# A new order of the work inside each attention step, and one multiply moved from VectorE to GpSimd

## The chip, the cores and the metric

The kernel runs on one core of a Trainium2 chip. The metric is the device time of one execution in microseconds. Before the change the median of three runs is 933.6 us (932.96 to 934.84).

## The reference

One layer of a small language model: a token lookup, causal attention whose output is fed back as queries twice, and a mixture of experts without any nonlinearity.

```python
h = take(W, x)                                # x: [2, 1024] tokens, W: [50257, 256]
n = layernorm(h)
q, k, v = split(n @ Wqkv.T + b)               # 16 heads of 16
ctx = q
for _ in range(3):                            # the same k, v each time
    scores = einsum('bthd,bshd->bhts', ctx, k * 16 ** -0.5) + causal_mask
    ctx = einsum('bhts,bshd->bthd', softmax(scores), v)
h = h + ctx @ out_w.T + out_b
mid = einsum('amh,ehn->aemn', layernorm(h), w1)   # 8 experts, all of them
h = h + einsum('aemn,enh->amh', mid, w2)          # so the sum over e of w1[e] @ w2[e] is one matrix
```

All inputs and outputs are float32.

## The kernel before

**Three parts.** Up to about 190 us the kernel gathers the tokens, projects queries, keys and values, and multiplies the experts' weights into one matrix. Then come the attention steps, to about 895 us; the output projection and the experts' product follow. The change is about the attention steps.

**Steps.** Two batches times four groups of four heads make 8 groups, and with three rounds (`ROUNDS`) there are 24 steps, numbered 0 to 23; a step takes one group through one round over all 1024 tokens. Steps 0 to 7 are the first round. To keep float32 accuracy in bfloat16 matmuls, queries and keys are split into three bfloat16 parts (high, middle, low), stacked in 96 rows. They lie in DRAM (`q_d`, `k_d`) and are loaded two steps ahead.

**What a step computes.** In step n TensorE does three kinds of work:
- *Row scores of step n+1* (`nat`, written A in the order, 38 units, four PSUM banks in rotation): queries by keys, to find each row's maximum. VectorE reduces each unit straight from PSUM (`row_max`, line 803); after nat 11 and nat 37, the last of each half of the tokens (T = 0 and T = 1), `finish_max` (line 810) makes the negated maxima. GpSimd splits them into three parts (`parts`), TensorE turns them (`max`), ScalarE copies them to `mrow` (line 659), and SyncE copies them with three small DMAs into rows 96 to 98 of the stacked queries (`max_to_stack`, line 426).
- *Key scores of step n* (`st(quad, chunk)`, written B, 40 units): keys by queries plus those three rows, so that the maximum is already subtracted. ScalarE takes the exponential (line 671), GpSimd zeroes the masked half of diagonal blocks (line 568). The first key score of each half, st(0,0) for T = 0 and st(4,0) for T = 1, waits on `max_in[T]` for those DMAs to have landed.
- *Value products* (`pv`, written V, 12 units, float32): exponentials by values and a column of ones, which gives the denominators. A step starts with the last two of the step before (pv -2 and -1).

**The context.** When a half is summed, VectorE turns it out of PSUM (`copy`, line 818), takes the reciprocal of the denominators (line 823) and multiplies (`ctx`, line 831). In steps 1 to 16 the context of the step before is split for its next round: ScalarE rounds it (`hi`), GpSimd subtracts (`rest`, line 573), ScalarE rounds (`mid`), GpSimd subtracts again (`low`), and VectorE turns the parts (`qt0`: high and middle, line 843; `qt1`: low, line 838), each time raising `q_rows`. SyncE then writes them to DRAM (line 455). In steps 17 to 23 VectorE turns the finished context at the place of `qt0` instead (`turn_last`, line 851) and SyncE copies it to `xT` (line 436).

**What sets the order.** Each engine runs its own stream in order and waits on semaphores. The string `ORDER` is read by `plan_step` into one list of words, `PLAN`; TensorE, ScalarE, VectorE and GpSimd each walk this list once a step and do what belongs to them at each word. SyncE does not follow `PLAN`: its step is written out by hand (lines 439 to 459):

```python
def step(s, has_ctx, has_split, has_next, has_load=True):
    max_to_stack(s, 1)
    ...
        load(s.add(2))
    ...
    if has_split:
        sp.wait_ge(q_rows, 2 * c.n + 4)
        for a in range(HG):
            sp.dma_start(q_d[at]...[a], qT[32 * a:32 * a + 32])...
    if has_next:
        max_to_stack(s.add(1), 0)
```

`q_rows` starts at 2, and `c` is the step before `s`, so the wait is for both `qt` turns made in step s. In steps 17 to 22 the eight copies of `context_out` stand there instead, behind a wait on `ctx_turned`.

Of the kernel before, what the change touches and what calls it, by code (L numbers as in the profile page):

```python
# [28 lines left out]
ALU = mybir.AluOpType  # L29
# [5 lines left out]
P = 128  # L35
B = 2
S = 1024
D = 256
HD = 16
# [5 lines left out]
BG = B * GROUPS  # L45
STEPS = ROUNDS * BG
# [37 lines left out]
for _q in QUADS:  # L84
# [12 lines left out]

ORDER = """
    A A B B A A B B B A A B max1 V V A  # L100
    B B A copy1 B ctx0 A B A ctx1 B A A B V V
    hi A B B B A A rest B V V copy0 A A B B
    A mid A B A B A B A low parts0 B A B qt0 B
    B A A V V B A A A B qt1 B A B A B
    A B A max0 B A B V V B B A A A B B
    B A A B V V B parts1
"""

# [113 lines left out]
def over_steps(step):  # L223

    for n in range(STEPS):
        step(Step(0, n), has_ctx=n > 0, has_split=0 < n <= STEPS - BG, has_next=n < STEPS - 1)

def layer(nc, x, tok_w, wqkv, bqkv, out_w, out_b, w1, w2, out):
    with ExitStack() as ctx:  # L230
# [53 lines left out]
        cT = sb("cT", [P, 2, 16, 32], F32)  # L284
        rden = sb("rden", [P, 2, 16], F32)
        cn = sb("cn", [P, 16, 2, HD], F32)
# [45 lines left out]
        ctx_turned, den_ready, ctx_ready = sem("ctx_turned"), sem("den_ready"), sem("ctx_ready")  # L332
# [147 lines left out]
        @block.gpsimd  # L480
        def _(pool):
            count = [0]

            def link(ins):

                count[0] += 1
                ins.then_inc(pchain, 1)
                pool.wait_ge(pchain, count[0])

            link(pool.memset(identf[:], 0.0))  # L490
            pool.affine_select(out=identf[:], in_=identf[:], compare_op=ALU.not_equal, fill=1.0,
                               base=0, pattern=[[-1, P]], channel_multiplier=1).then_inc(consts, 1)
            pool.wait_ge(consts, 1)
            pool.tensor_copy(identb[:], identf[:]).then_inc(consts, 1)
            link(pool.memset(mask_l[:], 0.0))

            pool.affine_select(out=mask_l[:], in_=mask_l[:], compare_op=ALU.not_equal, fill=125.0,
                               base=0, pattern=[[-1, P]], channel_multiplier=1).then_inc(consts, 1)
            link(pool.memset(mask_r[:], 0.0))
            pool.affine_select(out=mask_r[:], in_=mask_r[:], compare_op=ALU.is_ge, fill=NEG / 125.0,  # L500
                               base=0, pattern=[[-1, P]], channel_multiplier=1).then_inc(consts, 1)
            pool.memset(vt[:], 1.0).then_inc(consts, 1)
            pool.wait_ge(idx_ready, 1)
            for k in range(NT):
                pool.indirect_dma_start(
                    out=h[:, k, :], out_offset=None, in_=tok_w,
                    in_offset=bass.IndirectOffsetOnAxis(ap=idx[:, k:k + 1], axis=0)).then_inc(gathered[k // 4], 16)

            def load_w1(e):
                if e >= 4:  # L510
                    pool.wait_ge(w_turned, 4 * (e - 1))
                pool.dma_start(w1b[:, e % 2], w1[e].rearrange("(k p) n -> p k n", p=P)).then_inc(w1_loaded[e % 2], 16)

            def load_w2(e):
                if e >= 4:
                    pool.wait_ge(w_mul, e - 1)
                pool.dma_start(w2b[:, e % 2], w2[e].rearrange("(k p) n -> p k n", p=P)).then_inc(w2_loaded[e % 2], 16)

            pool.wait_ge(w_mul, 2)
            for e in range(2, 4):  # L520
                load_w1(e)
                load_w2(e)
            pool.wait_ge(consts, 5)
            for u in range(2):
                pool.memset(kst[KS:KM, u, :], 1.0).then_inc(ones_set, 1)
                pool.wait_ge(ones_set, u + 1)

            pool.wait_ge(hn_ready, 4)
            pool.wait_ge(in_b, 16 * 2)
            pool.tensor_tensor(h[:], h[:], bias_o[:].unsqueeze(1).broadcast_to([P, NT, D]),  # L530
                               ALU.add).then_inc(h_biased, 1)
            pool.wait_ge(h_biased, 1)
            for r in range(4):
                pool.wait_ge(part_out[r], 16 * 8)
            pool.memset(kst[KS:KM, 2, :], 1.0).then_inc(ones_set, 1)
            pool.wait_ge(ones_set, 3)
            load_w1(4)
            for e in range(5, NEXP):
                load_w1(e)
                load_w2(e - 1)  # L540
            load_w2(NEXP - 1)

            def split_max(s, T):

                done = 8 * s.n + 4 * T
                wait_alone(pool, max_neg, 2 * s.n + T + 1, pool_tally)
                if s.n > 0:
                    pool.wait_ge(key_ready, max_unit(s.n - 1, T) + 1)
                pool.tensor_copy(msp[:, T, 0, :], negm[:, T]).then_inc(max_split, 1)
                wait_alone(pool, max_split, done + 1, pool_tally)  # L550
                pool.tensor_tensor(mrest[:, T], negm[:, T], msp[:, T, 0, :], ALU.subtract).then_inc(max_split, 1)
                wait_alone(pool, max_split, done + 2, pool_tally)
                pool.tensor_copy(msp[:, T, 1, :], mrest[:, T]).then_inc(max_split, 1)
                wait_alone(pool, max_split, done + 3, pool_tally)
                pool.tensor_tensor(msp[:, T, 2, :], mrest[:, T], msp[:, T, 1, :], ALU.subtract).then_inc(max_split, 1)

            def step(s, has_ctx, has_split, has_next):
                c = s.add(-1)
                for what, *at in PLAN:
                    if what == "parts" and has_next:  # L560
                        split_max(s.add(1), at[0])
                    if what == "st" and QUADS[at[0]][4] and at[1] == len(head_chunks(QUADS[at[0]][2])[0]) - 1:

                        qd = at[0]
                        pitch = head_chunks(QUADS[qd][2])[1]
                        pool.wait_ge(key_used, exp_unit(s.n, qd) + 1)
                        v = prob[:, qd % PROBS, 0:HG * pitch].rearrange("p (h c) -> p h c", c=pitch)[:, :, 0:P]
                        pool.affine_select(out=v, in_=v, compare_op=ALU.is_ge, fill=0.0, base=0,  # L568
                                           pattern=[[0, HG], [1, P]], channel_multiplier=-1).then_inc(mask_done, 1)
                    if what == "rest" and has_split:  # L570

                        wait_alone(pool, split_act, 2 * c.n + 1, pool_tally)
                        pool.tensor_tensor(crest[:], cn[:], qn[:, 0], ALU.subtract).then_inc(split_pool, 1)
                    if what == "low" and has_split:
                        wait_alone(pool, split_act, 2 * c.n + 2, pool_tally)
                        wait_alone(pool, q_rows, 2 * c.n + 2, pool_tally)
                        pool.tensor_tensor(qn[:, 2], crest[:], qn[:, 1], ALU.subtract).then_inc(split_pool, 1)  # L577

            split_max(Step(0, 0), 0)
            split_max(Step(0, 0), 1)  # L580
            over_steps(step)

        @block.scalar
# [121 lines left out]
        def _(dve):  # L706
# [110 lines left out]
                    dve.wait_ge(ctx_ready, 2 * s.n)  # L817
                dve.transpose(cT[:, T].rearrange("p k c -> p (k c)"), ps[:, PV_BANK, :]).then_inc(pv_copied, 1)  # L818

            def divide(s, T, split):  # L820

                dve.wait_ge(pv_copied, 2 * s.n + T + 1)
                dve.reciprocal(rden[:, T], cT[:, T, :, HD]).then_inc(den_ready, 1)
                dve.wait_ge(den_ready, 2 * s.n + T + 1)
                if T == 0 and split:
                    dve.wait_ge(q_rows, 2 * s.n + 2)
                elif T == 0:
                    dve.wait_ge(q_rows, 2 * (STEPS - BG) + 2)
                    if not (isinstance(s.n, int) and s.n == STEPS - BG):
                        dve.wait_ge(ctx_turned, s.n - (STEPS - BG))  # L830
                dve.tensor_tensor(cn[:, :, T, :], cT[:, T, :, 0:HD], rden[:, T].unsqueeze(2).broadcast_to([P, 16, HD]),  # L831
                                  ALU.mult).then_inc(ctx_ready, 1)

            def turn_parts(s, lo):

# [39 lines left out]
            def step(s, has_ctx, has_split, has_next):  # L875
                for what, *at in PLAN:
# [9 lines left out]
                    if what == "copy" and (at[0] == 0 or has_ctx):  # L886
                        turn_context(s if at[0] == 0 else s.add(-1), at[0])
                    if what == "ctx" and has_ctx:
                        divide(s.add(-1), at[0], has_split)
                    if what == "qt" and has_split:  # L890
                        turn_parts(s.add(-1), at[0])
                    if what == "qt" and at[0] == 0 and has_ctx and not has_split:
# [8 lines left out]
                    w_add(at, at % 2)  # L901
            over_steps(step)
            last_step = Step(0, STEPS - 1)
            divide(last_step, 0, False)
            tail_norm(0)
            turn_context(last_step, 1)
            divide(last_step, 1, False)
            turn_last(last_step)
            tail_norm(1)
            for u in range(TAIL_FIRST, len(TAIL)):  # L910
# [230 lines left out]
```

## Time and profile before

| | |
|---|---|
| median of three runs | 933.6 us |
| the profiled execution | 933.07 us, its span 931.3 us |
| mean granted TensorE clock | 0.974 |
| VectorE, row maxima (line 803) | 912 times, 540.9 us busy |
| ScalarE, exponentials (line 671) | 960 times, 462.3 us busy |
| GpSimd | 251.0 us busy, 27% |

The profile is of one execution; times are in us from the start of the span. Engine names are PE (TensorE matmuls), PEld (its weight loads), DVE (VectorE), ACT (ScalarE), POOL (GpSimd) and SP (SyncE); a trailing q is the engine's own queue, which issues DMAs. A row of a timeline merges like instructions that follow one another: start, length, engine, line, operation, output<-input, how many, and in brackets the idle time of the engine before them and what ended it. Matmuls are pipelined and their ends are modelled, so starts say more than lengths. PEclk is the granted clock as a share of full speed.

### The profile page before, as it was taken

The page shows a single profiled execution, that of the slowest core. Times are in us where ns is not written, and L with a number is a line of the kernel's source. Part 1 is how long each engine was busy: PE and PEld are TensorE (multiplying, and loading weights), DVE is VectorE, ACT ScalarE, POOL GpSimd, SP SyncE. Part 2 cuts the span into 40 slices and gives each one's busy share as a digit, 9 for nine tenths or more (in the row PEclk, how much of TensorE's full clock was granted, in tenths as well). Part 3 has the DMA queues.
Part 4 walks back from the last instruction along what each step waited for, and adds up shares of the span by engine and source line. Part 5 has one row for each costly group of instructions (what it writes and reads, how often), then busy time and mean ns, then how long its engine had stood idle before and what let it go on. Part 6 is the DMA issues. An engine that isn't in the chain of part 4 may idle for free.

```text
span 931.3 us, 17206 instructions
## 1 busy us (share of the span) xinstructions
PE 855.4 (92%) x6146; PEld 429.6 (46%) x6146; DVE 718.3 (77%) x1335; ACT 543.1 (58%) x1152; POOL 251.0 (27%) x460
## 2 busy tenths in 40 slices
PE   2986867999999999999999999999999999999978
PEld 2753655754434444344444444444444344443447
DVE  1288203688899888998889988999888898888436
ACT  3253411156767666776677666766666666666641
POOL 7323210013223332333222332223331122211210
PEclk8998977999999999999999999999999999999989
DMA  8385799144466545765457644676446664450012
GB/s 274 103 261 145 199 223 234 64 58 70 76 109 97 70 82 81 109 93 75 76 87 109 91 69 81 89 109 74 84 77 89 104 76 68 78 91 14 8 26 82
DMA packets 54332, 93.22 MB, mean 100 GB/s; under 512 B 13268, under 2 KB 39144, under 8 KB 51944
## 3 DMA queue, kind: packets, MB, share of 16 engines
q1 hardware_dynamic: 47592, 73.26, 47.1%
q0 software_dynamic: 4032, 14.68, 5.8%
q10 hardware_dynamic: 2624, 4.19, 1.3%
q8 instruction: 49, 0.80, 0.4%
q14 instruction: 35, 0.29, 0.1%
HBM read 70.53 MB, written 18.87 MB: 96 GB/s over the span
## 4 chain that ended last, share of the span: by engine, by line
PE 68%; DVE 14%; ACT 8%; issue 4%; DMA 3%; SPq 2%; POOL 1%; ACTq 0%; POOLq 0%; DVEq 0%
PE ps L1043 20%; PE ps L1012 17%; PE ps L1028 16%; DVE mx L803 8%; PE ps L950 6%; ACT work L671 5%; PE ps L1015 4%; PE ps L1079 3%; DMA work<-in_L_ffn_w 2%; DVE cT L818 2%; PE ps L935 1%; DVE qst L751 1%; ACT qst L622 1%; DVE hn L728 1%; PE ps L992 1%
## 5 line engine op out<-in xcount | busy, mean ns | idle before, releaser
L803 DVE TENSOR_REDUCE mx<-ps 128x1 f32<-128x512 f32 (+3 forms) x912 | 540.9, 649 | 96.6 <-PE ps L1015 55.3
L671 ACT ACTIVATE work<-ps 128x512 f32<-128x512 f32 (+1 forms) x960 | 462.3, 563 | 199.1 <-PE ps L1028 197.9
L1012 PE MATMUL ps<-kst,qst 96*128 96x512 bf16 (+3 forms) x1152 | 315.5, 329 | 7.9 <-DVE mx L803 6.6
L1028 PE MATMUL ps<-qst,kst 99*128 99x512 bf16 (+3 forms) x1152 | 302.5, 327 | 8.0 <-ACT work L671 5.1
L568 POOL TENSOR_SCALAR_AFFINE_SELECT work<-work 128x512 f32<-128x512 f32 x192 | 127.6, 670 | 387.5 <-ACT work L671 387.3
L1043 PE MATMUL ps<-work,vst 128*32 128x512 f32 (+3 forms) x2304 | 215.8, 492 | 0.7 <-POOL work L568 0.7
L1012 PEld LDWEIGHTS ps<-kst,qst 96*128 96x128 bf16 x1152 | 111.4, 97 | 132.9 <-DVE mx L803 86.4
L1028 PEld LDWEIGHTS ps<-qst,kst 99*128 99x128 bf16 x1152 | 100.1, 97 | 149.4 <-issue 54.4
L1015 PE MATMUL ps<-mask_r,mask_l 128*128 128x128 bf16 x768 | 147.9, 219 | 0.0
L1043 PEld LDWEIGHTS ps<-work,vst 128*32 128x32 f32 x2304 | 60.2, 109 | 92.7 <-issue 48.8
L1015 PEld LDWEIGHTS ps<-mask_r,mask_l 128*128 128x128 bf16 x768 | 75.3, 98 | 15.1
L950 PE MATMUL ps<-work 128*128 128x256 f32 x256 | 63.4, 402 | 10.6 <-issue 10.6
L950 PEld LDWEIGHTS ps<-work 128*128 128x128 f32 x256 | 51.0, 204 | 19.4 <-issue 11.5
L596 ACT COPY work<-ps 128x512 f32<-128x512 f32 x32 | 18.1, 587 | 63.1 <-PE ps L935 62.6
L763 DVE TENSOR_TENSOR w<-w,ps 128x512 f32<-128x512 f32 x8 | 5.5, 687 | 47.3 <-PE ps L950 47.3
L992 PE MATMUL ps<-xT,wT 128*128 128x512 f32 x64 | 31.3, 645 | 11.1 <-ACT xT L630 11.1
L818 DVE STREAM_TRANSPOSE cT<-ps 128x512 f32<-128x512 f32 x48 | 33.9, 705 | 4.0 <-PE ps L1043 4.0
L935 PE MATMUL ps<-identf,work 128*128 128x128 f32 x128 | 22.0, 324 | 12.6 <-DMA work<-in_L_ffn_w 7.5
L577 POOL TENSOR_TENSOR qn<-crest,qn 128x512 bf16<-128x512 f32 x16 | 18.5, 1157 | 53.7 <-ACT qn L685 53.7
L859 DVE TENSOR_TENSOR h<-h,ps 128x512 f32<-128x512 f32 x16 | 10.6, 684 | 19.7 <-PE ps L1079 19.6
L992 PEld LDWEIGHTS ps<-xT,wT 128*128 128x128 f32 x64 | 12.9, 207 | 27.6 <-issue 15.2
L682 ACT CAST qn<-cn 128x512 bf16<-128x512 f32 x16 | 9.9, 617 | 26.5 <-DVE cn L831 26.5
(88 smaller groups left out, 467.9 us busy)
## 6 DMA issues: line engine op xcount, KB each, us to landing
qst<-q_parts SPq DMA_DIRECT2D x144, 128.0 KB, 6.8
kst<-k_parts SPq DMA_DIRECT2D x144, 128.0 KB, 7.4
work<-in_L_ffn_w POOLq DMA_DIRECT2D x12, 1024.0 KB, 12.8
vst<-v_ones SPq DMA_DIRECT2D x24, 512.0 KB, 10.9
q_parts<-qT SPq DMA_DIRECT2D x64, 96.0 KB, 2.0
work<-in_L_ffn_w ACTq DMA_DIRECT2D x4, 1024.0 KB, 9.6
v_ones<-vt SPq DMA_DIRECT2D x16, 256.0 KB, 3.6
q_parts<-qst SPq DMA_DIRECT2D x16, 192.0 KB, 2.8
```

Source lines behind the costliest of these rows:

```text
L568: pool.affine_select(out=v, in_=v, compare_op=ALU.is_ge, fill=0.0, base=0, pattern=[[0, HG], [1, P]], channel_multiplier=-1).then_inc(mask ...
L671: act.activation(dst, src, ACT.Exp).then_inc(key_used, 1)
L803: dve.tensor_reduce(mx[:, heads[0]:heads[-1] + 1, i, half], src, AX.X, ALU.max).then_inc(nat_used, 1)
L818: dve.transpose(cT[:, T].rearrange("p k c -> p (k c)"), ps[:, PV_BANK, :]).then_inc(pv_copied, 1)
L935: last = pe.transpose(ps[:, (4 * e + part) % W_RING, at:at + P], w1b[:, r, kc, P * k:P * (k + 1)], identf[:])
L950: last = pe.matmul(ps[:, W_BANK[r], m * D:(m + 1) * D], w1T[:, r, k, m * P:(m + 1) * P], w2b[:, r, k, :], start=(k == 0), stop=(k == 7))
L992: last = pe.matmul(bank, wT[:, kc, a * P:(a + 1) * P], xT[:, kc, 512 * c:512 * c + 512], start=(kc == 0), stop=(kc == 1))
L1012: last = pe.matmul(o, qst[0:KS, s.u, q0:q0 + P], kst[0:KS, s.u, S * a + k0:S * a + k0 + w], start=True, stop=not diag)
L1015: last = pe.matmul(o[:, w - P:w], mask_l[:], mask_r[:], start=False, stop=True)
L1028: last = pe.matmul(ps[:, ST_BANK + unit % ST_RING, x_h * w:(x_h + 1) * w], kst[0:KM, s.u, S * a + P * j:S * a + P * (j + 1)], qst[0:KM, s. ...
L1043: last = pe.matmul(ps[32 * a:32 * a + 32, PV_BANK, off:off + w], vst[:, s.u, j, a, :], prob[:, qd % PROBS, a * pitch:a * pitch + w], start ...
L1079: last = pe.matmul(bank[:, D * r:D * (r + 1)], xT[:, kc, k * P:(k + 1) * P], w[:, kc, :], start=(kc == 0), stop=(kc == 1))
```

## The change

The order string is written anew: the same words, placed differently. As read by `plan_step`, `ctx0` moves to the front of a step; st(0,0) comes before nat 0; the twelve value products, which stood in six pairs, stand in eight groups (pv -2 and -1; 0; 1 to 3; 4; 5; 6; 7; 8 and 9); `hi` comes after pv 3; `rest`, `mid` and `low` move together behind pv 5; `qt0` moves from behind nat 22 to behind nat 27, `qt1` from behind nat 27 to behind nat 37; `max0` comes after pv 7, `copy0` directly before nat 16.

The multiply of the context by the reciprocals leaves `divide` on VectorE and becomes `scale_context` on GpSimd, at the same word `ctx`, with the waits that it had and two more (on `den_ready`, and on GpSimd's own earlier subtraction). After the last step GpSimd runs it twice more.

```diff
--- before.py
+++ after.py
@@ -97,13 +97,13 @@
 
 
 ORDER = """
-    A A B B A A B B B A A B max1 V V A
-    B B A copy1 B ctx0 A B A ctx1 B A A B V V
-    hi A B B B A A rest B V V copy0 A A B B
-    A mid A B A B A B A low parts0 B A B qt0 B
-    B A A V V B A A A B qt1 B A B A B
-    A B A max0 B A B V V B B A A A B B
-    B A A B V V B parts1
+    ctx0 B A A B B A A B A B A V V max1 B
+    A copy1 B A A B B A A B B V B B A A
+    ctx1 B A A B B A B V V V hi B copy0 A B
+    A B A V parts0 B B A B A A B A B A B
+    A V rest mid A low A A B B B V B B qt0 A
+    A A B A B V max0 A B A B B A A A B
+    B A B qt1 V V parts1 B
 """
 
 
@@ -554,9 +554,24 @@
                 wait_alone(pool, max_split, done + 3, pool_tally)
                 pool.tensor_tensor(msp[:, T, 2, :], mrest[:, T], msp[:, T, 1, :], ALU.subtract).then_inc(max_split, 1)
 
+            def scale_context(s, T, split):
+
+                pool.wait_ge(den_ready, 2 * s.n + T + 1)
+                if T == 0 and split and s.n > 0:
+                    pool.wait_ge(q_rows, 2 * s.n + 2)
+                    pool.wait_ge(split_pool, 2 * s.n)
+                if T == 0 and not split:
+                    pool.wait_ge(q_rows, 2 * (STEPS - BG) + 2)
+                    if s.n > STEPS - BG:
+                        pool.wait_ge(ctx_turned, s.n - (STEPS - BG))
+                pool.tensor_tensor(cn[:, :, T, :], cT[:, T, :, 0:HD], rden[:, T].unsqueeze(2).broadcast_to([P, 16, HD]),
+                                   ALU.mult).then_inc(ctx_ready, 1)
+
             def step(s, has_ctx, has_split, has_next):
                 c = s.add(-1)
                 for what, *at in PLAN:
+                    if what == "ctx" and has_ctx:
+                        scale_context(c, at[0], has_split)
                     if what == "parts" and has_next:
                         split_max(s.add(1), at[0])
                     if what == "st" and QUADS[at[0]][4] and at[1] == len(head_chunks(QUADS[at[0]][2])[0]) - 1:
@@ -579,6 +594,8 @@
             split_max(Step(0, 0), 0)
             split_max(Step(0, 0), 1)
             over_steps(step)
+            scale_context(Step(0, STEPS - 1), 0, False)
+            scale_context(Step(0, STEPS - 1), 1, False)
 
 
         @block.scalar
@@ -817,19 +834,10 @@
                     dve.wait_ge(ctx_ready, 2 * s.n)
                 dve.transpose(cT[:, T].rearrange("p k c -> p (k c)"), ps[:, PV_BANK, :]).then_inc(pv_copied, 1)
 
-            def divide(s, T, split):
+            def divide(s, T):
 
                 dve.wait_ge(pv_copied, 2 * s.n + T + 1)
                 dve.reciprocal(rden[:, T], cT[:, T, :, HD]).then_inc(den_ready, 1)
-                dve.wait_ge(den_ready, 2 * s.n + T + 1)
-                if T == 0 and split:
-                    dve.wait_ge(q_rows, 2 * s.n + 2)
-                elif T == 0:
-                    dve.wait_ge(q_rows, 2 * (STEPS - BG) + 2)
-                    if not (isinstance(s.n, int) and s.n == STEPS - BG):
-                        dve.wait_ge(ctx_turned, s.n - (STEPS - BG))
-                dve.tensor_tensor(cn[:, :, T, :], cT[:, T, :, 0:HD], rden[:, T].unsqueeze(2).broadcast_to([P, 16, HD]),
-                                  ALU.mult).then_inc(ctx_ready, 1)
 
             def turn_parts(s, lo):
 
@@ -886,7 +894,7 @@
                     if what == "copy" and (at[0] == 0 or has_ctx):
                         turn_context(s if at[0] == 0 else s.add(-1), at[0])
                     if what == "ctx" and has_ctx:
-                        divide(s.add(-1), at[0], has_split)
+                        divide(s.add(-1), at[0])
                     if what == "qt" and has_split:
                         turn_parts(s.add(-1), at[0])
                     if what == "qt" and at[0] == 0 and has_ctx and not has_split:
@@ -901,10 +909,10 @@
                     w_add(at, at % 2)
             over_steps(step)
             last_step = Step(0, STEPS - 1)
-            divide(last_step, 0, False)
+            divide(last_step, 0)
             tail_norm(0)
             turn_context(last_step, 1)
-            divide(last_step, 1, False)
+            divide(last_step, 1)
             turn_last(last_step)
             tail_norm(1)
             for u in range(TAIL_FIRST, len(TAIL)):
```

## Rows read from the trace of the kernel before

**Rows 1.** Page of the profile, part 1: busy time, share, instructions

```profile
PE 855.4 (92%) x6146; PEld 429.6 (46%) x6146; DVE 718.3 (77%) x1335; ACT 543.1 (58%) x1152; POOL 251.0 (27%) x460
```

**Rows 2.** Busy time per engine (us, instructions) in two steps; then clock, DMA, GB/s

```profile
396.50:425.82 29.32, 28.68 (x229) 12.54 (x227) 26.57 (x48) 20.29 (x44) 9.21 (x18) 1.00 0.57 88
689.85:719.00 29.15, 28.28 (x230) 12.42 (x228) 25.50 (x47) 19.41 (x43) 6.95 (x16) 1.00 0.56 83
```

**Rows 3.** Chain of waits in one step: start us, us, what

```profile
421.53 0.43 PE ps L1028 x2
...
424.00 1.64 PE ps L1043 x16
...
426.67 0.43 PE ps L1028 x2
```

**Rows 4.** Waits: who waited for whom, total us, times, longest

```profile
PEld ps L1012 <- DVE mx L803: 86.4, 241, 1.0
```

**Rows 5.** Timeline of SyncE's DMA issues, 414 to 428 us: start, us

```profile
418.66 1.74 SPq L455 DMA_DIRECT2D q_parts<-qT  x4
420.51 1.77 SPq L426 DMA_DIRECT2D qst<-mrow  x3
```

**Rows 6.** Timeline of VectorE, 414 to 431 us: start, us

```profile
417.94 0.69 DVE L838 STREAM_TRANSPOSE qT<-qn 128x512 bf16<-128x512 bf16 x1
...
422.22 3.08 DVE L803 TENSOR_REDUCE mx<-ps 128x1 f32<-128x512 f32 x5 [0.89 <-PE ps L1012]
```

**Rows 7.** Line 426, 396 to 426 us: duration ns, starts; time to landing

```profile
L426 SPq DMA_DIRECT2D qst<-mrow x6: 502/589/592, 400.6 to 421.7; - x6
...
DMA to landing us min/median/max: 1.6/1.7/1.7
```

**Rows 8.** Timeline of VectorE, 402 to 412 us

```profile
402.45 0.71 DVE L818 STREAM_TRANSPOSE cT<-ps 128x512 f32<-128x512 f32 x1
403.08 0.21 DVE L823 RECIPROCAL rden<-cT 128x16 f32<-128x16 f32 x1
403.33 0.42 DVE L831 TENSOR_TENSOR cn<-cT,rden 128x256 f32<-128x256 f32 x1
403.67 1.28 DVE L803 TENSOR_REDUCE mx<-ps 128x1 f32<-128x512 f32 x2
```

**Rows 9.** Groups by line and shape: busy us, mean ns, idle before

```profile
L803 DVE TENSOR_REDUCE mx<-ps 128x1 f32<-128x384 f32 x192 | 98.3, 544 | 21.4 <-PE ps L1015 21.3
...
L573 POOL TENSOR_TENSOR crest<-cn,qn 128x512 f32<-128x512 f32 x16 | 18.6, 1161 | 25.1 <-ACT qn L682 25.1
...
L551 POOL TENSOR_TENSOR mrest<-negm,msp 128x16 f32<-128x16 f32 x48 | 10.5, 219 | 8.9 <-POOL msp L549 8.9
```

**Rows 10.** Line 455, whole span: duration ns min/median/max, first and last start

```profile
L455 SPq DMA_DIRECT2D q_parts<-qT x64: 302/431/1442, 242.7 to 683.8; - x64
```

**Rows 11.** Busy time in seven stretches of the first part; PEclk is the granted clock

```profile
50.08:52.67 2.59, 0.00 (x1) 0.03 (x1) 2.59 (x3) 0.00 (x0) 1.98 (x1) 1.00 1.05 403
117.70:121.85 4.15, 0.00 (x1) 0.01 (x1) 0.69 (x1) 0.00 (x0) 0.89 (x1) 0.77 1.07 240
121.85:126.80 4.95, 4.95 (x20) 4.32 (x21) 0.00 (x0) 2.34 (x4) 0.70 (x1) 0.50 1.05 192
135.40:140.90 5.50, 0.02 (x2) 0.04 (x1) 0.00 (x0) 0.64 (x2) 0.70 (x1) 0.65 1.04 261
140.90:143.86 2.96, 2.96 (x7) 2.42 (x8) 0.00 (x0) 0.00 (x0) 0.00 (x0) 0.50 1.06 191
154.80:159.90 5.10, 0.00 (x0) 0.01 (x1) 1.04 (x3) 0.40 (x1) 0.00 (x0) 0.77 0.98 293
159.90:164.30 4.40, 4.38 (x10) 3.16 (x11) 0.16 (x1) 0.00 (x0) 0.00 (x0) 0.50 0.98 354
```

**Rows 12.** Timeline of SyncE's DMA issues, 705 to 717 us

```profile
713.04 1.85 SPq L426 DMA_DIRECT2D qst<-mrow  x3
```

**Rows 13.** Timeline of VectorE, 705 to 709 us

```profile
707.26 0.69 DVE L851 STREAM_TRANSPOSE ctxT<-cn 128x512 f32<-128x512 f32 x1
```

## The prediction

> **What bounds the kernel now.** I read the page first: TensorE is marked busy for 92% of the span, VectorE for 77% [rows 1]. Then I cut single steps out of the 24 that fill 190 to 880 us. In a step of the first two rounds VectorE is busy 26.57 of 29.32 us, TensorE 28.68; in a step of the last round 25.50 and 28.28 of 29.15 [rows 2]. TensorE's busy time is flattering, since overlapping matmuls are drawn long. The chain of waits has the true pitch: 0.43 us for two matmuls of 512 columns, 1.64 us for two value products of 512 and 384 columns [rows 3]. A step has 18,432 columns of row scores, 4,096 of masks, 18,432 of key scores and 4,608 x 4 in float32 value products: 59,392 at 0.215 us per 512, 24.9 us. So some 4.4 us of a step are lost, and the waits say most to whom: weight loads of row scores stood 86.4 us behind VectorE's maxima [rows 4]. The two engines take turns in waiting: VectorE idles up to 0.9 us while value products run, and then cannot keep up with row scores.
>
> What sets the start of the next step is read last, from SyncE. It works strictly in order. In step n it sends the four writes of the turned context (q_parts) once both `qt` turns are done, and only after them the three little copies that put the maxima of step n+1 into its queries. Those copies are what key score st(0,0) of step n+1 waits for. Before, `qt1` ends at 417.94 + 0.69 = 418.63; the writes start at 418.66, the copies at 420.51 [rows 5, 6]; the third copy starts 0.59 before the end of their 1.77 us, at 421.69, and lands 1.7 us later, at 423.4 [rows 5, 7]. So **from the end of `qt1` to the landing are 4.8 us**. St(0,0) runs at 426.67 [rows 3]: the landing has 3.3 us to spare, and no wait shows.
>
> **The change, part by part.**
>
> *The multiply.* VectorE loses two multiplies a step; each holds it from 403.33 to 403.67, 0.34 us [rows 8]: 0.7 us a step. GpSimd gains them. It has run no 256-element multiply with a broadcast; its nearest rows are 1.161 us for 512 and 0.219 for 16 elements [rows 9]; halfway on that line, 0.67 us, is my value. GpSimd is busy only 9.2 us of a step [rows 2], so the time itself is hidden; not hidden is the later release of `hi` on ScalarE, by at most 1.161 - 0.34 = 0.8 us and perhaps by nothing, and `hi` now stands 11 words of the order behind `ctx1` instead of 7. I take 0. At the very end of the kernel one multiply lies open: +0.3 us (0 to 0.8).
>
> *The order, TensorE's share.* Value products stand in 8 groups a step instead of 6. A group costs about 0.2 us in switching (1.64 us against 1.505 for its columns [rows 3], and a little ahead of it): +0.4 us. In return they are spread out, VectorE idles less, and I find no place where a row score would still find its four banks full. Left to itself a step would be 24.9 + 8 x 0.2 + some 1.2 of small losses = 27.7 us.
>
> *The order, and SyncE.* The move that decides is `qt1`: it goes from behind nat 27 to behind nat 37, the last row maximum of the step, with only st(11,0), pv 8, pv 9 and st(11,1) after it on TensorE (2.1 us with switching), and st(0,0) is now the first TensorE word of a step. Nothing in SyncE's program moves with it. So the 4.8 us start when almost no TensorE work is left to cover them. Counted from st(0,0):
> - VectorE's first row maximum starts at 0.75 us (st(0,0) and four short heads of nat 0).
> - Its work from there to the end of `qt1`: five maxima take 3.08 us [rows 6], less the overlap of 0.08 us each that is 0.60 per maximum, and 0.465 for one of 384 columns (0.544 long [rows 9]). So 30 x 0.60 + 8 x 0.465 = 21.7; two `finish_max` at 0.22, 0.4; two context turns of 0.63 (402.45 to 403.08 [rows 8]), 1.3; one reciprocal, 0.2 (the other falls into the wait); the big `qt0` turn 1.15 (estimate from twice the bytes of `qt1`), `qt1` 0.69 [rows 6]. Sum 25.45.
> - Its waits for TensorE in between: none at best; at worst what a step has now, 29.32 - 26.57 = 2.75 [rows 2]. Walking both engines along the new order at these pitches I find 0.3 before nat 6, 0.8 before nat 19 (behind pv 4), 0.2 before nat 28, 0.4 before nat 32 and 0.2 in crumbs: 1.9.
> - `qt1` ends at 0.75 + 25.45 + 1.9 = 28.1. Plus 4.8, plus 0.1 until the matmul runs: **33.0 us** (31.1 to 33.9) against 29.32: +3.7 (+1.8 to +4.6).
>
> The first and last of the 64 q_parts writes, 242.7 and 683.8 [rows 10], are those of 16 steps, so 16 starts are late: 16 x 3.7 = 59 us (29 to 73).
>
> *The clock.* TensorE ends a step at about 27.7 and waits until 33.0: 5.2 us idle, 16 times. The trace has idle stretches of that length in its first part. After 4.15, 5.50 and 5.10 us of idling the granted clock was 0.50, the 1.2 GHz level, for the next 4.95, 2.96 and 4.40 us of full work; an idle stretch of 2.59 us kept 1.00 [rows 11]. So I expect the fall in nearly every one of the 16. At 0.50 for 4.1 us on average TensorE falls 2.05 us behind (1.5 to 2.5), at the head of the step, where VectorE lives from hand to mouth; the last wait of VectorE for TensorE (nat 32) passes the delay on to `qt1`. 16 x 2.05 = 33 us (0 if the clock holds, to 40). The Trainium skill, "TensorE: Matmul & The Clock Gate", section "HAM oscillation — how this bites in real kernels", says the same of a loop whose every turn ends in a wait for a transfer: each turn starts again at the lower clock. By it all 16 would fall; the rows above agree.
>
> *The last round.* Without splitting SyncE instead waits for `ctxT`, sends eight copies, then the maxima. Now the turn ends at 707.95, the maxima start at 713.04 [rows 12, 13], the third lands 1.26 + 1.7 us later: 8.05 us after the turn. In the new order that turn stands where `qt0` does, behind nat 27: 0.75 + 17.7 of VectorE work + 1.2 of waits + 0.69 = 20.3. So st(0,0) at 20.3 + 8.05 + 0.1 = 28.5 against 29.15 [rows 2]: six starts, -4 us (0 to -9 if TensorE's own 27.7 sets the pace). There TensorE idles under 1 us, and the clock holds.
>
> *The rest.* Step 0 has no context, -0.3; the last step has two more switches, +0.4; the tail's multiply +0.3: together +0.4.
>
> **Sum.** 59 + 33 - 4 + 0.4 = +88 us on the profiled execution, which took 933.07 us around its span of 931.3; the median of the runs, 933.6, lies 0.5 above it. Forecast **1022 us**.
>
> **Rivals.**
> - *The stall, but at full clock.* If the idle is cut short (row waits near zero, a stall nearer 3.5 us) or falls so that the clock isn't lowered, the 33 us go: 989 us; with the low end of the stall, 959. For it: 2.59 us of idling was forgiven. Against: 5.2 expected, and every stretch over 4 us was not. 0.22.
> - *Faster.* SyncE's wait is covered, and the new order gives what it takes away, VectorE's backlog: 22 steps at 27.7 instead of 29.3, 22 x 1.6 = 36 us, 898 us. It decides from the point where `qt1` ends 4.9 us or more before TensorE reaches the next st(0,0). For it: the waits of rows 4 would go. Against: TensorE has 2.1 us of work behind nat 37, and even without a single loss 23.2 us of columns up to nat 37, 0.7 + 0.1 + 0.7 on VectorE and 4.9 make 29.4, no less than now. 0.04.
> - *Worse.* The multiply on GpSimd, the `rest` behind it (1.161 us [rows 9]) and ScalarE's `mid`, now neighbours in the order, stand in a row: ScalarE is held at `mid` for up to one `rest`, exponentials come late, and the head of the step, already slow, passes it on: 16 x 1.2 = 19 us more, 1041; or the low clock lasts nearer 6 us each time, 1037. For it: the gap between `rest` and `low` shrinks from 18 words to 3. Against: GpSimd has nothing else to do there and can start `rest` long before. 0.08.
> - *No change*, if gains between stalls just repay them: 0.02.
>
> **How the numbers follow.** The forecast has 0.64, its own range 990 to 1044 (stall 29 to 73, clock 24 to 40, not all ends together). Taking in the rival at full clock down to 966 gives 966 to 1044 for 8 in 10. Faster by over 0.2% (about what a measurement of this kernel can tell from no change) 0.04, within it 0.02, slower 0.94.
>
> **What would show it.** In the trace after: the three maxima copies of the next step right behind the q_parts writes, 4.8 us after the end of `qt1`; a wait of TensorE for the DMA into qst before st(0,0), 16 times about 5 us, some 80 us in all; steps of about 35 us in the first two rounds and 28.5 in the last; a granted clock of 0.50 behind each long wait; waits of row scores for VectorE far below 86 us; GpSimd multiplies of 0.5 to 0.8 us. Wrong would be: steps under 29.3 us in the first two rounds, no wait for qst, or the long wait with the clock at 1.00 throughout.

## The result, and the profile after

| | before | after |
|---|---|---|
| median of 4 runs each | 933.28 us | 1030.17 us |
| the profiled execution, its span | 933.07, 931.3 us | 1028.96, 1027.1 us |
| ratio of the runs, 95% interval | | 1.1035 [1.1015, 1.1055] |

The change makes the kernel 10% slower. The page of the profile after, part 1 and the granted clock of part 2, beside [rows 1]:

```profile
PE 876.4 (85%) x6146; PEld 454.6 (44%) x6146; DVE 702.3 (68%) x1287; ACT 565.6 (55%) x1152; POOL 273.7 (27%) x508
...
PEclk9998988998998899899989888988998999999989
```

VectorE has 48 instructions less, GpSimd 48 more, and the share of every engine but GpSimd (27% as before) falls: they wait. The clock now dips all the way through the steps. Next, stretches of the kernel after (columns as in [rows 2]; PEclk is the third number from the end): a step of the second round, the idle stretch at its end, the head of the next step; then a step of the last round, its idle end, the head behind it.

```profile
425.40:461.71 36.31, 30.83 (x226) 14.14 (x227) 26.12 (x46) 21.35 (x44) 10.15 (x20) 0.88 0.47 71
456.23:461.71 5.48, 0.00 (x0) 0.01 (x1) 0.47 (x2) 0.38 (x1) 1.88 (x6) 0.77 0.36 76
461.71:465.42 3.71, 3.71 (x21) 2.51 (x22) 1.41 (x3) 1.68 (x3) 0.00 (x0) 0.50 0.02 4
811.14:840.70 29.56, 27.81 (x226) 12.73 (x227) 24.67 (x45) 20.25 (x42) 7.37 (x18) 1.00 0.55 82
838.95:840.70 1.75, 0.00 (x0) 0.00 (x1) 0.00 (x0) 0.38 (x1) 1.22 (x5) 1.00 0.04 7
840.70:844.30 3.60, 3.60 (x22) 2.32 (x23) 1.91 (x3) 1.68 (x3) 0.66 (x2) 0.60 0.00 0
```

The same end of a step engine by engine; these rows answer to [rows 5, 6]. VectorE:

```profile
452.65 3.07 DVE L820 TENSOR_REDUCE mx<-ps 128x1 f32<-128x512 f32 x5
455.76 0.19 DVE L827 TENSOR_REDUCE negm<-mx 128x16 f32<-128x32 f32 x1
455.86 0.70 DVE L846 STREAM_TRANSPOSE qT<-qn 128x512 bf16<-128x512 bf16 x1
...
463.21 1.33 DVE L820 TENSOR_REDUCE mx<-ps 128x4 f32<-128x512 f32 x2 [6.51 <-PE ps L1023]
```

SyncE's DMA issues:

```profile
456.59 1.74 SPq L455 DMA_DIRECT2D q_parts<-qT  x4
458.44 2.10 SPq L426 DMA_DIRECT2D qst<-mrow  x3
```

TensorE:

```profile
455.94 0.28 PE L1036 MATMUL ps<-qst,kst 99*128 99x128 bf16 x2
461.71 0.61 PE L1036 MATMUL ps<-qst,kst 99*128 99x512 bf16 x1 [5.48 <-DMA qst<-mrow]
462.11 0.31 PE L1020 MATMUL ps<-kst,qst 96*128 96x128 bf16 x1
```

Read them in this order: the last maximum, `finish_max`, `qt1` to 456.56; 0.03 us later SyncE writes, then copies; TensorE has been done since 456.2 and starts st(0,0) at 461.71, named by the profile itself as held by the copies. The waits over the whole span, the first two for st(0,0), the third against [rows 4]:

```profile
PEld ps L1036 <- DMA qst<-mrow: 97.6, 23, 5.7
PE ps L1036 <- DMA qst<-mrow: 93.5, 22, 5.5
...
PEld ps L1020 <- DVE mx L820: 24.0, 40, 0.8
```

So the new order does cure what bounded the kernel before, the wait of row scores for VectorE (86.4 to 24.0 us; it is 19.3 in sync_first below, where no stall gives VectorE time to catch up), and buys it with a new wait of 93.5 us: 83.8 in the 16 late starts that the prediction names, the rest in the last round. (PE and PEld show the same wait twice.)

### The profile page after: what moved, and what is told of

It reads as the page before. It is cut to its first block, busy times and chain, and to the rows that moved or that the text cites. A ratio compares the mean times of both kernels' runs of the same rounds, so it can differ in the third digit from the quotient of the medians.

```text
span 1027.1 us, 17205 instructions
## 1 busy us (share of the span) xinstructions
PE 876.4 (85%) x6146; PEld 454.6 (44%) x6146; DVE 702.3 (68%) x1287; ACT 565.6 (55%) x1152; POOL 273.7 (27%) x508
## 4 chain that ended last, share of the span: by engine, by line
PE 69%; DVE 10%; DMA 7%; SPq 6%; ACT 3%; issue 3%; POOL 1%; POOLq 0%; ACTq 0%; DVEq 0%
PE ps L1036 19%; PE ps L1020 19%; PE ps L1051 17%; DVE mx L820 6%; PE ps L1023 5%; PE ps L958 5%; DMA qst<-mrow 4%; PE ps L1087 3%; DMA work<-in_L_ffn_w 3%; SPq L455 2%; SPq L426 2%; ACT work L688 1%; DVE qst L768 1%; DVE qT L846 1%; PE ps L943 1%
## 5 line engine op out<-in xcount | busy, mean ns | idle before, releaser
L688 ACT ACTIVATE work<-ps 128x512 f32<-128x512 f32 (+1 forms) x960 | 475.8, 554 | 271.1 <-PE ps L1036 254.2
L1036 PE MATMUL ps<-qst,kst 99*128 99x512 bf16 (+3 forms) x1152 | 317.5, 341 | 95.7 <-DMA qst<-mrow 93.5
L1020 PE MATMUL ps<-kst,qst 96*128 96x512 bf16 (+3 forms) x1152 | 338.2, 347 | 0.0
L583 POOL TENSOR_SCALAR_AFFINE_SELECT work<-work 128x512 f32<-128x512 f32 x192 | 121.8, 634 | 435.5 <-ACT work L688 435.5
L1051 PE MATMUL ps<-work,vst 128*32 128x512 f32 (+3 forms) x2304 | 227.8, 498 | 0.9 <-POOL work L583 0.7
L1023 PE MATMUL ps<-mask_r,mask_l 128*128 128x128 bf16 x768 | 164.8, 239 | 0.0
L1020 PEld LDWEIGHTS ps<-kst,qst 96*128 96x128 bf16 x1152 | 119.4, 105 | 86.5 <-DVE mx L820 24.0
L1023 PEld LDWEIGHTS ps<-mask_r,mask_l 128*128 128x128 bf16 x768 | 84.3, 110 | 33.8 <-issue 13.2
L958 PEld LDWEIGHTS ps<-work 128*128 128x128 f32 x256 | 51.1, 204 | 20.3 <-issue 12.3
L1000 PE MATMUL ps<-xT,wT 128*128 128x512 f32 x64 | 29.8, 620 | 9.8 <-ACT xT L647 9.8
L567 POOL TENSOR_TENSOR cn<-cT,rden 128x256 f32<-128x256 f32 x48 | 29.7, 620 | 23.3 <-DVE rden L840 23.3
L676 ACT COPY mrow<-ps 48x128 bf16<-48x128 bf16 x48 | 12.4, 258 | 42.4 <-PE ps L1060 42.4
```

The source lines that it names most:

```text
L688: act.activation(dst, src, ACT.Exp).then_inc(key_used, 1)
L958: last = pe.matmul(ps[:, W_BANK[r], m * D:(m + 1) * D], w1T[:, r, k, m * P:(m + 1) * P], w2b[:, r, k, :], start=(k == 0), stop=(k == 7))
L1000: last = pe.matmul(bank, wT[:, kc, a * P:(a + 1) * P], xT[:, kc, 512 * c:512 * c + 512], start=(kc == 0), stop=(kc == 1))
L1020: last = pe.matmul(o, qst[0:KS, s.u, q0:q0 + P], kst[0:KS, s.u, S * a + k0:S * a + k0 + w], start=True, stop=not diag)
L1023: last = pe.matmul(o[:, w - P:w], mask_l[:], mask_r[:], start=False, stop=True)
L1036: last = pe.matmul(ps[:, ST_BANK + unit % ST_RING, x_h * w:(x_h + 1) * w], kst[0:KM, s.u, S * a + P * j:S * a + P * (j + 1)], qst[0:KM, s. ...
```

## The experiments

Every kernel was timed beside the kernel before, which took 938.1, 939.8, 936.1 or 934.4 us there, so ratios are compared. The changed kernel is at 1.1035.

**One word of the order, alone.** The kernel before, with `qt1` where the change puts it:

```diff
-    B A A V V B A A A B qt1 B A B A B
+    B A A V V B A A A B B A B A B
-    B A A B V V B parts1
+    B A A qt1 B V V B parts1
```

> The kernel before with a single word of its order moved: qt1 from behind nat 27 to behind nat 37. The rest of the order and the multiply on VectorE stay. Theory: the maxima land about 4 us after TensorE reaches st(0,0) in 16 steps, the clock falls there too, 933 + 16 x (3.5 to 6) = 989 to 1029, say 1010 us. If it takes the other moves of the order or the multiply to make the stall: 928 to 940.

Measured: 1038.69 us, ratio 1.1049 [1.0998, 1.1101]. The direction and the mechanism hold, the size was set too low: starts of st(0,0) lie 35.9 us apart on average in steps 2 to 16, 6.5 more than before. The waits show why it is even worse than the whole change: the new wait comes on top of the old one, which the old order keeps.

```profile
PEld ps L1012 <- DVE mx L803: 90.9, 241, 1.0
PEld ps L1028 <- DMA qst<-mrow: 73.3, 16, 4.9
PE ps L1028 <- DMA qst<-mrow: 69.6, 16, 4.7
```

**The same word put back.** The changed kernel with

```diff
-    A V rest mid A low A A B B B V B B qt0 A
+    A V rest mid A low A A B B B V B B qt0 qt1 A
-    B A B qt1 V V parts1 B
+    B A B V V parts1 B
```

> The changed kernel with one word of the order moved back: qt1 directly behind qt0. Theory: the writes of the turned context start some 7 us earlier, the wait for qst goes in the steps of the first two rounds (about 28 us instead of 35.2, 16 times 7.2 = 115 us), the last round stays as it is in the changed kernel (29.5 to 30.9 us a step, since its turn stands at qt0): 914 us (900 to 925). If the order's other moves or the multiply cost the time: 990 us or more.

Measured: 905.83 us, 0.9637 [0.9591, 0.9683]. Steps of the first two rounds take 27.6 to 27.9 us, those of the last 29.1 to 30.8. One word is worth the whole slowdown and more.

**The order kept, SyncE mended.** The changed kernel, in which SyncE issues the copies before it waits for the turns:

```diff
+                if has_next:
+                    max_to_stack(s.add(1), 0)
                 if has_ctx:
                     c = s.add(-1)
...
                     sp.sem_inc(scratch[c.u], 16 * (CWRITES - QWRITES))
-                if has_next:
-                    max_to_stack(s.add(1), 0)
```

> The changed kernel, with SyncE's three copies of the next step's first maxima issued before its wait for both qt turns (or for the turned context) instead of behind it; nothing else moves. Theory (the late qt1 turn holds up those copies, TensorE waits for them and the clock falls): the wait for qst is gone, steps take 27.7 to 28.2 us in all rounds, the granted clock stays at 1.00 between 200 and 860 us, and the time is 896 to 910 us. Rival 1 (the new order itself, with eight groups of value products, costs the time): 990 us or more. Rival 2 (the multiply on GpSimd holds up hi, rest and mid): 990 us or more as well.

Measured: 898.29 us, 0.9555 [0.9511, 0.9600]. It was run again beside the later ones:

> The same kernel as sync_first, for comparison on one chip with the others: 0.955 of the kernel before, 893 to 900 us.

896.95 us, 0.9533 [0.9497, 0.9569]. A step of the second and one of the third round of the first run:

```profile
389.56:417.20 27.64, 27.64 (x229) 12.69 (x228) 25.79 (x47) 21.05 (x44) 10.15 (x20) 1.00 0.61 93
...
722.13:749.77 27.64, 27.64 (x229) 12.68 (x228) 24.67 (x46) 20.14 (x42) 7.84 (x18) 1.00 0.61 88
```

In these two steps TensorE never pauses, at full clock, and a step no longer depends on the round: 20 of the 23 starts of st(0,0) lie 27.64 or 27.65 us behind the one before. With `qt1` as late as before, the copies alone are what was in the way.

**The clock by itself.** The changed kernel with work for TensorE in the wait; its results are overwritten by st(0,0):

```diff
+                if unit >= ST_RING:
+                    pe.wait_ge(key_used, unit - ST_RING + 1)
+                if qd == 0 and ci == 0 and 2 <= s.n <= STEPS - BG + 1:
+                    for _ in range(20):
+                        pe.matmul(ps[:, ST_BANK + unit % ST_RING, :], kst[0:KS, s.u, 0:P],
+                                  qst[0:KS, s.u, 0:512], start=True, stop=True)
                 if j == 0 and ci == 0:
                     pe.wait_ge(max_in[T], 48 * (s.n + 1))
-                if unit >= ST_RING:
-                    pe.wait_ge(key_used, unit - ST_RING + 1)
```

> The changed kernel, in which TensorE runs 20 matmuls of 512 columns into the bank that st(0,0) is about to overwrite, just before it waits for the maxima, in steps 2 to 17: 4.3 us of work at full clock in a wait of some 5.4 us. The copies land no earlier. Theory (the low clock costs 2.05 us a step beside the stall): the granted clock stays at 1.00, steps of the first two rounds take 33.0 instead of 35.2 us, 996 us (985 to 1005). If the low clock cost nothing, because VectorE sets the pace at the head of a step: 1025 to 1031. If the filler came on top: over 1040.

Measured: 994.56 us, 1.0582 [1.0531, 1.0633]. A step and the stretch at its end in which TensorE waited before:

```profile
416.11:449.30 33.19, 32.14 (x247) 14.61 (x247) 25.80 (x46) 21.15 (x44) 10.15 (x20) 1.00 0.51 78
443.93:449.30 5.37, 4.32 (x21) 1.77 (x19) 0.45 (x2) 0.38 (x1) 1.87 (x6) 1.00 0.36 77
```

The stretch is as long as ever (5.37 us), the clock stays at 1.00, and starts lie 33.1 us apart on average (steps 2 to 16) against 35.3 in the changed kernel. The low clock is worth the difference, 2.2 us a step, and the stall the rest.

**The two halves of the change.** The new order with the multiply on VectorE, against the changed kernel:

```diff
...
+                dve.tensor_tensor(cn[:, :, T, :], cT[:, T, :, 0:HD], rden[:, T].unsqueeze(2)...
...
-                pool.tensor_tensor(cn[:, :, T, :], cT[:, T, :, 0:HD], rden[:, T].unsqueeze(2)...
...
```

> The new order with the multiply left on VectorE: the other half of the change by itself. Theory: the stall stays; of the two multiplies one falls into the wait, the other (0.34 us) lies ahead of qt1 in 16 steps, +5 us on the changed kernel: 1.109 of the kernel before (1.10 to 1.12), about 1035 us where the changed kernel takes 1030. If the multiply on GpSimd had a part in the slowdown: 1.09 or less.

Measured: 1032.15 us, 1.1020 [1.0992, 1.1049]. No different from the changed kernel; the +5 us that I expected of VectorE's extra work can't be told from none. The multiply has no part in the slowdown. And the old order with the multiply on GpSimd, against the changed kernel, whose order string goes back whole:

```diff
-    ctx0 B A A B B A A B A B A V V max1 B
+    A A B B A A B B B A A B max1 V V A
...
```

> The kernel before, its old order, with the multiply moved to GpSimd and nothing else. VectorE loses 0.7 us of its 26.57 us a step, in a kernel whose row scores waited 86.4 us for it. Theory (the multiply is harmless and slightly useful; all of the slowdown lies in the place of qt1): 0.2 to 0.5 us a step, 922 to 929 us on a chip where the kernel before takes 933. Rival (the multiply on GpSimd holds up hi, rest and mid): 935 to 950 us.

Measured: 921.36 us, 0.9812 [0.9777, 0.9846], a larger gain than expected (0.988 to 0.996). The spans of the two traces, 919.2 and 931.3 us, differ by 12 us; against the kernel before beside it the gain is 18, and the last section has a likely reason. A step with splitting takes 28.89 instead of 29.32 us, one of the last round 28.33 instead of 29.15:

```profile
394.02:422.91 28.89, 28.32 (x229) 12.68 (x228) 25.80 (x47) 20.17 (x44) 10.08 (x21) 1.00 0.59 89
...
739.59:767.92 28.33, 27.90 (x229) 12.71 (x228) 24.62 (x46) 19.15 (x42) 7.78 (x19) 1.00 0.58 85
```

In the mended kernel the same half is worth nothing. The multiply back on VectorE, the copies first (the edits of order_only and sync_first together):

> The new order with the three maxima copies issued first on SyncE, and the multiply back on VectorE: 26.5 instead of 25.8 us of VectorE work in a step of 27.64. Theory (TensorE sets the pace of these steps): 898 to 906 us. If VectorE's slack of under 2 us was needed: 0.7 us a step more, 914 us.

896.58 us, 0.9547 [0.9514, 0.9580], the same as sync_first beside it. Once TensorE sets the pace, 0.7 us of VectorE's time are free.

**SyncE's order without the new order.** The kernel before with the copies first, the same edit as in sync_first:

> The kernel before, old order and multiply on VectorE, with SyncE's three maxima copies issued first. There they had 3.3 us to spare, and no wait showed. Theory: no change, 0.998 to 1.002 of the kernel before. If the copies cost something hidden in the old order too: under 0.995.

936.03 us, 0.9998 [0.9980, 1.0016]: no change against the kernel before beside it. The mend only matters where the copies are late. (Some of its steps are 0.5 us longer than those of the trace before, for another reason: see the last section.)

**Fewer groups.** From sync_first, pv 6 behind pv 5:

```diff
-    A V rest mid A low A A B B B V B B qt0 A
+    A V V rest mid A low A A B B B B B qt0 A
```

> The changed kernel with the three maxima copies first on SyncE, and pv 6 directly behind pv 5: seven groups of value products instead of eight. Each group costs TensorE about 0.2 us in switching: 24 x 0.2 = 5 us less than sync_first, 893 us, if VectorE keeps up with nat 25 to 31 and qt0 without a pause in between; if it doesn't, row scores wait for it and the time is 898 to 908 us.

907.94 us, 0.9659 [0.9624, 0.9693], slower than sync_first, but not for the reason that I gave: the wait of row scores for VectorE stayed at 19.3 us, as in sync_first; that of key scores for ScalarE rose from 66.0 to 73.3. So I dealt out the five key scores in a row:

```diff
-    A V V rest mid A low A A B B B B B qt0 A
+    A V V rest mid B A low B A B A B B qt0 A
```

> As seven_groups (maxima copies first on SyncE, pv 6 directly behind pv 5), but the five key scores st(7,2) to st(8,2), which stood in a row behind nat 27, are dealt out between nat 25, 26, 27 and low. In seven_groups a step took 28.10 us against 27.64 in sync_first, with TensorE held for 0.42 us behind st(8,0) and 0.27 us behind st(8,1). Theory (three banks and ScalarE's exponentials held up the row of five, not VectorE): those two waits go and the switching saved shows: about 27.45 us a step, 0.948 to 0.953 of the kernel before. Rival (VectorE can't take nat 25 to 31 without a pause): 0.960 or more.

897.76 us, 0.9615 [0.9589, 0.9640], outside the range that I gave for my theory and inside the rival's. Its waits over the span:

```profile
PEld ps L1036 <- ACT work L688: 51.5, 85, 0.8
...
PEld ps L1020 <- DVE mx L820: 11.2, 32, 0.5
```

Both were half right. A step of the last round, with less for VectorE to do, takes the 27.44 us that I had worked out; one with splitting 27.81, where TensorE stands about 0.3 us before nat 36 until VectorE has freed its bank. No version was faster than sync_first: by ratio, it and sync_multiply_dve lead, 4.5% faster than the kernel before.

## Why the prediction was right

The time was forecast at 1022 us (966 to 1044) and is 1030. By its steps:

*The stall.* Without a low clock at its head, step 1 shows the sum as it was made: `qt1` ends 28.1 us after st(0,0), and the next st(0,0) starts 33.0 us after that same st(0,0). The chain from the end of `qt1` to the next st(0,0) took 4.8 to 5.15 us in all 16, the idle 5.14 to 5.48 (5.2 was expected). Putting the word back, mending SyncE, and moving the one word alone each say the same: shown, not argued.

*The clock.* Expected at 2.05 us a step, measured at 2.2 by keeping TensorE busy. The rule cited from the Trainium skill ("TensorE: Matmul & The Clock Gate", section "HAM oscillation — how this bites in real kernels") was borne out in the 16 heads behind a late start: the granted clock was 0.50 or 0.51 over the first 3 us of each. Fifteen of these heads lie in steps 2 to 16, which came to 34.6 to 36.3 us, 35.3 on average, against 35.05 (33.0 + 2.05).

*Together.* From st(0,0) of step 1 to that of step 17 the two traces take 561.83 and 469.15 us, 92.7 more; 92 was the sum. With the clock held (busy_tensor) the same 16 steps take 529.4 us, so 60 of it is the stall (59 forecast) and 32 the clock (33 forecast for 16 heads; the sixteenth is that of step 17, in the last round).

*The last round* is the term that failed: -4 us were forecast and +7.8 measured (181.9 us from st(0,0) of step 17 to that of step 23, 174.1 before). Step 17 starts at the low clock and takes 32.1 us, against 29.7 in busy_tensor, which holds the clock there; these 2.4 us are the sixteenth fall, which the sum counts with the clock. The rest of the miss is the term's own. In steps 18, 20 and 22 the turned context is done 20.55 us after st(0,0) as worked out (20.3), but from the turn to the next st(0,0) it took 8.3 to 9.5 us in the six steps instead of 8.15: the maxima copies went out later behind the eight context copies (5.1 to 6.1 us after the turn, 5.1 in [rows 12, 13]) or landed later, for a reason that no run here shows. TensorE then idled 1.0 to 2.2 us, where I had written under 1, and behind the idle stretches of 1.75 and 1.90 us the clock fell, where I had written that it holds; in the steps behind them, 19 and 21, the turn came at 22.2 and 22.1 us.

*The total* came closer than its terms, by luck: 92.7 + 7.8 is 100.5 us, the two profiled executions differ by 95.9, and 88 was the sum. Of the 4.6 us between, 3.2 lie ahead of st(0,0) of step 0, in a part that the change leaves as it was and that varies among the traces (it ends between 189.2 and 196.9 us); the other 1.4 lie in step 0 and at the end, where +0.4 was forecast.

*The multiply.* 0.62 us on GpSimd against 0.67 taken between far ends, hidden as expected. (Only its wait on GpSimd's own subtraction is new: VectorE's multiply waited on `den_ready` too.) Columns as in [rows 7]:

```profile
L567 POOL TENSOR_TENSOR cn<-cT,rden x48: 618/619/624, 219.2 to 993.6; 128x256 f32<-128x256 f32 x48
```

*The rivals.* The stall at full clock, 989 us, is what busy_tensor brings about, and 1.0582 of 933.6 us is 988. The faster one had the right size for the wrong kernel: a gain of 36 us was worked out for the case that SyncE's wait is covered, and sync_first, in which the copies don't stand behind it, gains 40 us on the kernel before beside it, with steps of 27.64 us against 27.7. (The sum given against it, 29.4, comes to 29.6; nothing hangs on it.) "Worse" by way of GpSimd, `rest` and `mid` is ruled out: sync_first keeps them all where the change puts them, and order_only, without the multiply on GpSimd, is no faster than the change.

## What to carry to other kernels

When a list that orders several engines is laid out anew, look at the engine that does not follow it: here a queue of transfers with an order of its own, in which small copies that the next step needs at once stand behind large ones that nobody needs soon. Follow each moved word through that queue to the instruction that waits for its last transfer, and count what work is left to cover it. A wait that returns in every step can also be paid for at the clock, as here with 2.2 us for each idle stretch of some 5.2, so it can cost more than its length.

## What the runs showed of the hardware

GpSimd's longest masks are gone after the change. Line 568 before, line 583 after (duration ns min/median/max):

```profile
L568 POOL TENSOR_SCALAR_AFFINE_SELECT work<-work x192: 631/637/926, 196.1 to 894.2; 128x512 f32<-128x512 f32 x192
```

```profile
L583 POOL TENSOR_SCALAR_AFFINE_SELECT work<-work x192: 634/634/636, 193.5 to 989.5; 128x512 f32<-128x512 f32 x192
```

Before, 23 of the 192 masks ran beside a multiply of VectorE, and these 23 are the long ones (0.68 to 0.93 us; no other took over 0.65). It is the meeting that costs, not the engine that multiplies: in multiply_only, with the multiply on GpSimd in the old order, the longest mask takes 637 ns, and so it does in order_only, where VectorE keeps the multiply but no mask meets it. The Trainium skill, "SBUF — State Buffer", section "Who interferes with whom", says that a VectorE instruction with two inputs in SBUF contends with a GpSimd one that reads SBUF; these maxima agree. No run here takes the one input away and leaves the rest.

Which of the two pays can change from step to step. In the split steps before, the mask started 1 to 4 ns ahead of the multiply of `ctx0` and was the one held. In sync_old_order it started 5 or 6 ns ahead in 8 of the 16 split steps; there it kept its 635 ns, and the multiply took 904 instead of 425. Exactly these 8 steps took 29.8 us instead of 29.3. The multiplies of that run, then one of its steps of either kind (columns as in [rows 2]):

```profile
L831 DVE TENSOR_TENSOR cn<-cT,rden x48: 424/425/905, 227.8 to 902.6; 128x256 f32<-128x256 f32 x48
```

```profile
221.65:250.97 29.32, 28.68 (x229) 12.53 (x228) 26.58 (x49) 20.29 (x44) 9.18 (x19) 1.00 0.59 87
250.97:280.78 29.81, 28.81 (x229) 12.53 (x228) 27.07 (x49) 20.29 (x44) 9.02 (x19) 1.00 0.52 85
```

That is 0.49 us eight times, 3.9 of the 4.4 us by which the span of that run (935.7 us) is longer than that of the trace before (931.3). It may be part of why the kernel before took up to 939.8 us, and why multiply_only, which has no such multiply on VectorE, gained more than expected; those slower runs of the kernel before left no trace, so this isn't shown.
